# Four slots for the row blocks, the first block ahead, and test steps moved, in a four-layer graph network

## The diff under test

Row blocks get four slots instead of three (the fourth lies in memory that held the second throw-away output), features a semaphore of their own, and the diagonal and the scalars are loaded from ScalarE's queue. The first block's sum is made in two halves, by ScalarE and VectorE; TensorE runs its high halves before its low ones. Three test steps instead of four stand beside the first product; there the comparison precedes the low half. Small test steps share slots in two pairs. Two of the four weight parts move behind the second product's layer.

```diff
-SLOTS = 3
+SLOTS, ROW_SLOTS = 3, 4
-CHECKS_FIRST = {10: 0, 11: 1, 13: 2, 14: 3}
-
-CHECKS_SECOND = [(n,) for n in range(4, 14)] + [(14, 15)]
-WEIGHTS_AT = (12, 12, 14, 14)
-WEIGHT_PARTS = ((0, 0), (0, 1), (1, 0), (1, 1))
+CHECK_UNITS = tuple((n,) for n in range(12)) + ((12, 13), (14, 15))
+
+CHECKS_FIRST = {10: 0, 11: 1, 13: 2}
+WEIGHTS_AT = 12
...
+    row_stage = stage + [fourth]
...
+    def slot_part(i, plain):
+
+        u = unit_of[i]
+        at = i * P if i == CHECK_UNITS[u][0] else 0
+        return stage[(2 * u + plain) % SLOTS][:, at:at + N - i * P]
...
     def slot_free(n):
 
-        if n < T:
-            return [("row_sum", n + 1), ("B_made", n + 1)]
-        i, plain = divmod(n - CHECK, 2)
-        return [("miss" if plain else "asym", i + 1)]
+        if n < CHECK + SLOTS:
+            row = n - ROW_SLOTS if n < T else T - ROW_SLOTS + n - CHECK
+            return [("row_sum", row + 1), ("B_made", row + 1)] if row >= 0 else []
+        u, plain = divmod(n - SLOTS - CHECK, 2)
+        return [("miss" if plain else "asym", CHECK_UNITS[u][-1] + 1)]
...
-            sp.dma_start(a_diag, a["diag"]).then_inc(S("diag_in"), 16)
             for n in range(LOADS):
-                if n >= SLOTS:
-                    for name, value in slot_free(n - SLOTS):
-                        sp.wait_ge(S(name), value)
-                arrived = S(f"rows_in{n % SLOTS}")
+                for name, value in slot_free(n):
+                    sp.wait_ge(S(name), value)
+                arrived = S(f"checks_in{(n - CHECK) % SLOTS}")
                 if n < T:
-                    sp.dma_start(stage[n % SLOTS], a["adj"][n * P:(n + 1) * P, :]).then_inc(arrived, 16)
-                    sp.dma_start(x[:, n, :], a["x"][n * P:(n + 1) * P, :]).then_inc(arrived, 16)
+                    sp.dma_start(row_stage[n % ROW_SLOTS], a["adj"][n * P:(n + 1) * P, :])\
+                        .then_inc(S(f"rows_in{n % ROW_SLOTS}"), 16)
+                    sp.dma_start(x[:, n, :], a["x"][n * P:(n + 1) * P, :]).then_inc(S(f"x_in{n % 8}"), 16)
...
-                if n == 1:
-                    sp.dma_start(mem.scal[:], a["scalars"]).then_inc(S("scalars_in"), 16)
...
+            act.dma_start(a_diag, a["diag"]).then_inc(S("diag_in"), 16)
+            act.dma_start(mem.scal[:], a["scalars"]).then_inc(S("scalars_in"), 16)
+
             def summed(k):
-                act.wait_ge(S(f"rows_in{k % SLOTS}"), landed(k))
-                if k >= 2:
-                    act.wait_ge(S("row_sum"), k - 1)
-                act.activation(unread[k % 2], stage[k % SLOTS], ACT.Copy, accum_out=row_sum[:, k:k + 1])\
+                act.wait_ge(S(f"rows_in{k % ROW_SLOTS}"), 16 * (k // ROW_SLOTS + 1))
+                if k == 0:
+                    act.activation(unread[:, 0:HALF], stage[0][:, 0:HALF], ACT.Copy, accum_out=half_sums[:, 0:1])\
+                        .then_inc(S("half_sum"), 1)
+                    return
+                act.wait_ge(S("row_sum"), k)
+                act.activation(unread, row_stage[k % ROW_SLOTS], ACT.Copy, accum_out=row_sum[:, k:k + 1])\
                     .then_inc(S("row_sum"), 1)
...
-                for part, at in zip(WEIGHT_PARTS, WEIGHTS_AT):
-                    if m == at:
-                        weight_high(*part)
+                if m == WEIGHTS_AT:
+                    weight_high(0, 0)
+                    weight_high(0, 1)
...
             for n in range(ROUNDS):
                 turned(OWN, n)
+            weight_high(1, 0)
+            weight_high(1, 1)
...
+            def first_sum():
+
+                dve.wait_ge(S("rows_in0"), 16)
+                chained(dve.tensor_reduce(half_sums[:, 1:2], stage[0][:, HALF:N], axis=AX.X, op=ALU.add))
+                dve.wait_ge(S("half_sum"), 1)
+                dve.tensor_tensor(row_sum[:, 0:1], half_sums[:, 0:1], half_sums[:, 1:2], ALU.add)\
+                    .then_inc(S("row_sum"), 1)
...
+            constants()
+            first_sum()
             b_rows(0)
...
-                if k == 2:
-                    constants()
...
+                if i == HT + 1:
+                    v2_low(HT)
+                if i == HT + 2:
+                    v2_low(HT + 1)
+                    weight_deviation()
                 if i == HT + 4:
                     weight_steps()
-                v2_low(i)
-                if i == HT + 2:
-                    weight_deviation()
                 if i in CHECKS_FIRST:
                     symmetric(CHECKS_FIRST[i])
+                if i >= HT + 2:
+                    v2_low(i)
+                if i in CHECKS_FIRST:
                     scaled(CHECKS_FIRST[i])
...
                 summed_up(m)
-                checks = CHECKS_SECOND[m] if m < len(CHECKS_SECOND) else ()
+                checks = CHECK_UNITS[FIRST_UNITS + m] if FIRST_UNITS + m < len(CHECK_UNITS) else ()
...
                     bias_pair()
+                    weight_low(1, 0)
+                    weight_low(1, 1)
...
+            def first_block():
+
+                pe.wait_ge(S("B_made"), 1)
+                for h in range(2):
+                    pe.wait_ge(S(("v1_high", "v1_low")[h]), 1)
+                    for j in range(RESIDENT):
+                        pe.matmul(psum[:, j, :], B[:, 0, j * P:(j + 1) * P], v1[:, 0, h, :], start=(h == 0), stop=False,
+                                  skip_group_check=True)
```

More of the change, by code:

```diff
@@ L197, in structured @@
     v1, v2, v3 = pair_a, pair_b, pair_a
-    unread = [pair_b[:, 4 * b:4 * b + 4].rearrange("p k h d -> p (k h d)").bitcast(FP32) for b in range(2)]
+    unread, fourth = (pair_b[:, 4 * b:4 * b + 4].rearrange("p k h d -> p (k h d)").bitcast(FP32) for b in range(2))
     part_sum = [pair_b[:, 8 + n].rearrange("p h d -> p (h d)").bitcast(FP32) for n in range(len(FILLERS))]
@@ L270, in structured @@
     rho_sum = col(T)
+    half_sums = miss[:, 0:2]
     quarter, minus_quarter = col(), col()
@@ L283, in landed @@
     def landed(n):
-        return 16 * sum(2 if i < T else 1 for i in range(n % SLOTS, n + 1, SLOTS))
+        return 16 * sum(len(CHECK_UNITS[c // 2]) for c in range((n - CHECK) % SLOTS, n - CHECK + 1, SLOTS))
     CHECK = T
-    LOADS = CHECK + 2 * T
+    LOADS = CHECK + 2 * len(CHECK_UNITS)
+    FIRST_UNITS = len(CHECKS_FIRST)
+    unit_of = {i: u for u, unit in enumerate(CHECK_UNITS) for i in unit}
+    def slot_part(i, plain):
+        u = unit_of[i]
+        at = i * P if i == CHECK_UNITS[u][0] else 0
+        return stage[(2 * u + plain) % SLOTS][:, at:at + N - i * P]
     def turned_slot(i):
-        return stage[(CHECK + 2 * i) % SLOTS][:, i * P:N]
+        return slot_part(i, 0)
     def plain_slot(i):
-        return stage[(CHECK + 2 * i + 1) % SLOTS][:, i * P:N]
+        return slot_part(i, 1)
     def slot_free(n):
-        if n < T:
-            return [("row_sum", n + 1), ("B_made", n + 1)]
-        i, plain = divmod(n - CHECK, 2)
-        return [("miss" if plain else "asym", i + 1)]
+        if n < CHECK + SLOTS:
[3 more added lines that the diff above has]
+        return [("miss" if plain else "asym", CHECK_UNITS[u][-1] + 1)]
     SECOND, THIRD = HT, HT + T
@@ L349, in _ @@
             jump_ahead(sp)
-            sp.dma_start(a_diag, a["diag"]).then_inc(S("diag_in"), 16)
             for n in range(LOADS):
-                if n >= SLOTS:
-                    for name, value in slot_free(n - SLOTS):
-                        sp.wait_ge(S(name), value)
-                arrived = S(f"rows_in{n % SLOTS}")
+                for name, value in slot_free(n):
+                    sp.wait_ge(S(name), value)
+                arrived = S(f"checks_in{(n - CHECK) % SLOTS}")
                 if n < T:
-                    sp.dma_start(stage[n % SLOTS], a["adj"][n * P:(n + 1) * P, :]).then_inc(arrived, 16)
-                    sp.dma_start(x[:, n, :], a["x"][n * P:(n + 1) * P, :]).then_inc(arrived, 16)
-                else:
[L361 to L365, removed]
-                if n == 1:
-                    sp.dma_start(mem.scal[:], a["scalars"]).then_inc(S("scalars_in"), 16)
+                    sp.dma_start(row_stage[n % ROW_SLOTS], a["adj"][n * P:(n + 1) * P, :])\
+                        .then_inc(S(f"rows_in{n % ROW_SLOTS}"), 16)
+                    sp.dma_start(x[:, n, :], a["x"][n * P:(n + 1) * P, :]).then_inc(S(f"x_in{n % 8}"), 16)
+                else:
+                    u, plain = divmod(n - CHECK, 2)
+                    for i in CHECK_UNITS[u]:
+                        if plain:
+                            sp.dma_start(plain_slot(i), a["adj"][i * P:(i + 1) * P, i * P:N]).then_inc(arrived, 16)
+                        else:
+                            sp.dma_start(turned_slot(i), a["adjT"][i * P:(i + 1) * P, i * P:N]).then_inc(arrived, 16)
                 if n == SLOTS:
@@ L501, in _ @@
             jump_ahead(act)
+            act.dma_start(a_diag, a["diag"]).then_inc(S("diag_in"), 16)
+            act.dma_start(mem.scal[:], a["scalars"]).then_inc(S("scalars_in"), 16)
             def summed(k):
```

(45 more changed lines are left out.)

## The computation

```python
x = layernorm(x + L0(x, adj))              # x 2048x512, adj 2048x2048, float32
x = layernorm(x + L1(x, adj, ...))         # edge attention
x = layernorm(x + L2(x, adj, ...))         # quantised convolution
x = layernorm(x + L3(x, adj, ...))         # masked attention over adj, relu

def L0(x, coeff, A):                       # called with coeff = A = adj
    s = (A + A.T) * 0.5 + eye              # then scaled by deg ** -0.5 on both sides
    return (coeff @ scaled(s)) @ x

def L2(x, adj, scale, weight, ...):        # _act_quant, _weight_quant: rounding to 4 and 3 bits
    support = relu(quant(x) @ quant((weight - mean) / std))
    return (adj / scale) @ quant(support) * scale
```

## Where the time went without the edit

| what | value |
|---|---|
| time, median of 3 runs | 392.35 us |
| time of the profiled execution | 391.58 us |
| its span, slowest core | 388.7 us (cores: 381.2 to 388.7) |
| TensorE busy | 356.8 us (92%) |
| VectorE busy | 272.6 us (70%) |
| ScalarE busy | 169.5 us (44%) |
| GpSimd busy | 64.9 us (17%) |
| busy share of the DMA engines, 10 to 80 us | 0.95 to 1.02 |
| granted TensorE clock, 0 to 10 / 10 to 20 / 20 to 80 us | 1.00 / 0.83 / 1.00 |
| last loading block's products end | 81.79 us |

### One profiled run, no edit

One profiled execution on the slowest core, in us unless ns is written; L12 is line 12 of the kernel. 1 busy time (PEld: TensorE's weight loads), 2 busy tenths in 40 slices (PEclk: granted clock), 3 DMA queues, 4 the chain that ended last, 5 costly groups with the idle time before them and its releaser, 6 DMA issues.

```text
span 388.7 us, 5365 instructions; the slowest of 8 cores (381.2 to 388.7 us)
## 1 busy us (share of the span) xinstructions
PE 356.8 (92%) x2022; PEld 174.0 (45%) x2022; DVE 272.6 (70%) x540; ACT 169.5 (44%) x226; POOL 64.9 (17%) x139
## 2 busy tenths in 40 slices
PE   2689899999999979899999989998998999999894
PEld 1234344444444434344444435553445665555441
DVE  0777574589777667799886666895757573776874
ACT  1665675632143462465653342424234143355440
POOL 5222223300000001111211111112033322101001
PEclk9899999999999999999999999999999999999998
DMA  7999999980035558666444114003645533100001
GB/s 205 317 306 273 334 320 324 335 285 2 0 112 180 175 155 185 169 187 189 131 116 129 55 43 135 29 29 135 187 141 185 195 137 135 29 1 2 0 2 55
DMA packets 16204, 57.53 MB, mean 148 GB/s; under 512 B 2201, under 2 KB 2993, under 8 KB 12978
## 3 DMA queue, kind: packets, MB, share of 16 engines
q1 hardware_dynamic: 12530, 45.12, 38.3%
q0 software_dynamic: 1344, 7.87, 6.0%
q10 hardware_dynamic: 2304, 4.20, 2.8%
HBM read 52.45 MB, written 4.73 MB: 147 GB/s over the span
## 4 chain that ended last, share of the span: by engine, by line
PE 36%; DVE 18%; DMA 10%; ACT 6%; issue 4%; POOL 3%; SPq 0%; DVEq 0%; POOLq 0%; ACTq 0%
PE psum L1266 16%; PE psum L1366 9%; DMA arena<-in_adj 6%; PE psum L1299 3%; DMA arena<-in_adjT,arena 2%; DMA arena<-in_W_qT 2%; DVE arena L795 2%; ACT arena L526 2%; DVE arena L788 2%; ACT arena L524 1%; PE psum L1426 1%; PE psum L1551 1%; PE psum L1479 1%; PE psum L1450 1%; ACT big L517 1%
## 5 line engine op out<-in xcount | busy, mean ns | idle before, releaser
L1266 PE MATMUL psum<-big 128*128 128x512 f16 x744 | 165.6, 379 | 2.2 <-DVE big L735 2.2
L1266 PEld LDWEIGHTS psum<-big 128*128 128x128 f16 x744 | 71.8, 98 | 85.6 <-DVE big L735 2.7
L1366 PE MATMUL psum<-big 128*128 128x512 f16 x256 | 58.7, 379 | 0.4 <-DVE arena L1014 0.4
L1247 PE MATMUL psum<-big 128*128 128x512 f16 x224 | 52.6, 388 | 6.7 <-DVE big L710 6.6
L1247 PEld LDWEIGHTS psum<-big 128*128 128x128 f16 x224 | 21.3, 100 | 36.8 <-DVE big L710 12.5
L1366 PEld LDWEIGHTS psum<-big 128*128 128x128 f16 x256 | 24.2, 98 | 26.7 <-DVE arena L1014 0.9
L506 ACT ACTIVATE big<-arena 128x2048 f32<-128x2048 f32 x16 | 30.4, 1902 | 10.0 <-DMA arena<-in_x 10.0
L553 ACT ACTIVATE arena<-psum,small 128x512 f32<-128x512 f32 x16 | 11.0, 687 | 44.1 <-PE psum L1299 40.7
L517 ACT ACTIVATE big<-arena,small 128x512 f16<-128x512 f32 x16 | 11.4, 720 | 41.2 <-DVE arena L730 32.9
L788 DVE SCALAR_TENSOR_TENSOR arena<-arena 128x2048 f32<-128x2048 f32 (+15 forms) x16 | 20.6, 1287 | 11.6 <-DMA arena<-in_adj 11.6
L710 DVE SCALAR_TENSOR_TENSOR big<-arena,small,big 128x512 f16<-128x512 f32 x16 | 12.0, 751 | 22.1 <-ACT big L511 22.1
(11 more groups left out here) (230 smaller groups left out, 443.6 us busy)
## 6 DMA issues: line engine op xcount, KB each, us to landing
arena<-in_adj SPq DMA_DIRECT2D x17, 1024.0 KB, 7.7
arena<-in_x SPq DMA_DIRECT2D x16, 256.0 KB, 9.1
x_scratch<-arena ACTq DMA_DIRECT2D x16, 256.0 KB, 3.8
arena<-row_scratch SPq DMA_DIRECT2D x1, 1024.0 KB, 12.6
arena<-in_adjT SPq DMA_DIRECT2D x1, 1024.0 KB, 11.9
big<-in_L_w SPq DMA_DIRECT2D x1, 1024.0 KB, 13.1
arena<-in_W_k SPq DMA_DIRECT2D x1, 1024.0 KB, 6.8
arena<-in_W_qT SPq DMA_DIRECT2D x1, 1024.0 KB, 6.7
```

The source lines that it names most:

```text
L1247: last = pe.matmul(psum[:, j, :], B[:, k, j * P:(j + 1) * P], v1[:, k, h, :], start=(k == 0 and h == 0), stop=(k == T - 1 and h == 1), ski ...
L1266: last = pe.matmul(psum[:, bank(s), :], B[:, k, i * P:(i + 1) * P], v[:, k, h, :], start=(k == first and h == 0), stop=(k == T - 1 and h = ...
L1366: last = pe.matmul(psum[:, bank(THIRD + t), :], b_turned(t, k), v3[:, k, h, :], start=(k == 0 and h == 0), stop=(k == T - 1 and h == 1), s ...
```

## Measured

Change in run time: -1.2%.

The changed kernel took 388.33 us (386.9 to 388.56) against 392.63 us for the kernel before beside it. The recorded ratio is 0.9876, 95% interval 0.9833 to 0.9919; the quotient of the two medians alone would be 0.989. In some executions the cores of one die ran at a lower granted clock and took longer; the ratios leave these out, and so do the two times given for the test steps alone. The profiled execution took 388.56 us, with a span of 385.5 us on its slowest core, now core 7 (cores: 378.5 to 385.5).

A forecast was written before the change was run, and what follows sets the result against it. The prediction took TensorE, busy 92% of the span, to bound the kernel, so only its waits and late starts could be won. 2 + 2 + 1 = 5 us gave 387.3 us, range 383.5 to 391.0.

The forecast's parts named there:

- End of the first product: A test step holds VectorE before the last output, delaying the last scaled tile; moving it away was counted at 2 us.
- Second product: TensorE waits 3.3 us in three places for ScalarE's copy; the moved test step and weight work win 1 us.
- pairing only ends the tests at the same place: Beside the second product, pairing the small test steps was taken not to end the tests sooner; no separate size given.
- the forecast's own way to slower: Extra test beside second product makes later tests wait, TensorE's 3.3 us become 11, weights delay 2: 397 us; slower 0.07.
- Loading: From the start through all loading products: an earlier start, limited by the blocks' arrival, was counted at 2 us.
- its first step: At the start, waiting for the block alone and halving the 1.91 us sum should start TensorE 2 to 3 us earlier.
- Moved weights: Weight work moved away from beside the second product should hide behind the third product, with no cost in the sum.

## Afterwards

### Why the prediction was right, and where its terms were not

The main cause of the gain is the test steps, work on VectorE that only decides whether the fast path's answer is valid: three instead of four beside the first product, compared ahead of the low halves, and the small ones in pairs. With them went three waits of TensorE, 3.9 us in sum (means of the cores: 0.6, 1.4 and 1.9). With these steps alone changed the kernel took 387.24 us against 392.64 us, a ratio of 0.987 (0.976 to 0.998), as good as the whole change's 0.9876; with all of the change except the test steps it took 393.9 us against 395.03 us, 0.9968.

The forecast of 387.3 us, 5 us of gain, was met by 388.33 us, 4.3 us of gain. It was a sum of three terms, 2 us in loading, 2 us at the end of the first product and 1 us beside the second, less nothing for the moved weights. In the traces (means of the cores) these came to 0.9, 2.0, 1.7 and a loss of 1.3, together 3.3 of the 3.8 us by which TensorE's work ended sooner.

- **End of the first product, 2 us: right in cause, and in size on the slowest core.** A test step held VectorE, the last scaled tile came late and TensorE idled 2.24 us on the slowest core, 1.4 us as the mean of the eight. That wait is gone. The other 0.6 us was not in the forecast: the wait at the weight statistics, whose last operation on VectorE now ends at 100.0 us instead of 104.9. With the old test steps put back both returned, 1.6 and 0.6 us. The change also moved two low halves behind the next output, which takes VectorE's waits of 0.79 us for ScalarE from ahead of the statistics; what this part alone did was not tested, nor what fewer steps and the earlier comparison each did for the last tile.
- **Second product, 1 us: the saving came mostly from another place.** The step that failed is that pairing only ends the tests at the same place. Before, TensorE waited 1.9 us on every core for GpSimd's constants at the count of each row's neighbours, because the last test step asked for its rows late; it stood next in the list of TensorE's waits and was left out of the sum. Pairs remove it. They also make room for the added step: without them, with the steps at the same places, the kernel took 397.79 us against 395.03 us before, and TensorE's waits at the small product grew to 6.5 us. That is the forecast's own way to slower, later tests that wait for their rows in turn, and the pairs kept it off. Of the waits that the forecast did count on, those of the small product, the one behind the weight work went as foreseen (0.7 us to 0), but the one behind a test step that stands for its rows grew from 0.6 to 1.5.
- **Loading, 2 us: too large, and its first step failed.** Waiting for the block alone and halving its sum were to start the first products 2 to 3 us sooner. They started at 14.7 us instead of 14.3 (means). The forecast left out the idle products that TensorE runs ahead of the first block: they need what GpSimd makes of the diagonal, and the diagonal, now loaded from ScalarE's queue, was used from 6.1 us instead of 2.9 (means). With VectorE's half of the sum freed of its wait for the scalars, the first products still began only as the idle products ended, on all eight cores, and the ratio stayed at 0.9877. Loading ended 0.9 us sooner all the same. The first block's fourteen products, with no wait ahead of them, took 3.5 us instead of 4.8, and the later waits fell from 2.8 to 2.1 us; which part of the new loading won the latter was not tested. On another chip, the changed kernel with the old loading ended that stage 2.2 us later, yet took 390.71 us, where the change's ratio gives 390.1.
- **Moved weights, 0 us: they did not hide.** They were to hide behind the third product. They ran on VectorE (2.35 us) directly ahead of the query projection, and TensorE waited 2.0 us there on every core; the stage after the second product grew from 114.8 to 116.0 us. With them put back that wait went, and the kernel took 387.95 us against 395.03 us, a ratio of 0.9827, whose interval overlaps the whole change's. What the move saved, 0.7 us at the small product, stands in the second term.

So the sum came out in part by luck: 1.9 us at a wait that the forecast did not count stood in for what the loading lacked and the weights took. What each of these two is worth in the time, apart from its own stage, stays open: the intervals overlap.

### What to carry to other kernels

Work that only decides on validity still costs time where it sits ahead of a hand-over on a shared engine; put it behind the operation that the critical engine waits for, and look at what it then collides with. In a chain of load, compare and release, fetch the small last pieces together: the wait for one late piece is paid by every engine behind it. When an operand's load is moved to another queue or its preparation to another place, follow that operand to its first user; here the diagonal and the weights each took back part of what the rest had won.

### What the runs showed of the hardware

An 8 KB load landed later from another queue, beside a 1 MB load. Issued first in the queue of the row blocks (at 0.91 us on the slowest core before), the diagonal was used at 2.6 to 3.2 us on the eight cores; issued at 0.88 us from ScalarE's queue, 0.03 us ahead of the first row block in the other queue, it was used at 4.7 to 8.8. With the old loading put back in the changed kernel it was used at 2.7 to 3.5 us again. The Trainium skill, "DMA: Bandwidth & Descriptors", section "Issuing engines are not separate DMA queues", says that loads started by different engines run on the same 16 DMA engines and interleave; these numbers fit that, though no run here tells the queue from the neighbour.

A wait can cost more than its length. On the slowest core after, the wait of 3.46 us is followed by products at a lower granted clock:

```profile
162.70:164.40 1.70, 1.66 (x4) 0.58 (x5) 1.70 (x2) 0.00 (x0) 0.00 (x0) 0.50 0.86 280
164.40:170.00 5.60, 5.60 (x18) 2.12 (x17) 5.36 (x12) 4.33 (x5) 2.00 (x2) 0.62 0.46 85
```

These are stretches of that core with the granted clock third from the end: 0.50, the level of 1.2 GHz, for the four products behind the wait, and 0.62 on average in the next stretch. The four took 1.89 us and the next sixteen 5.74, where the same groups elsewhere took 1.03 and 3.62: 3.0 us on top of 3.46. Not every wait did this: on three other cores of the same execution waits of 1.9 to 2.5 us at the same place were followed by four products in 1.04 us.

The first block shows the same. On the slowest core before, TensorE waited 3.34 us ahead of it, the granted clock was 0.50 from 14.5 to 16.0 us, and its fourteen products took 4.73 us; on the slowest core after, the wait was 0.25, the clock 1.00 from 10 to 20 us, and they took 3.47. On two cores before they took 5.8 and 6.0 us at a recorded clock of 1.00, so the clock is not shown as the whole cause.
